# A conv layer and an attention layer on one core: main products as 64x64 tiles, attend and output on 512 columns, new orders

**Profiler page.** How to read it: one execution, slowest core, us unless ns; L and a number is a source line. 1 busy time by engine, 2 the same in 40 slices (tenths; PEclk the granted TensorE clock), 3 DMA queues, 4 the chain that set the end, 5 groups by cost and what they waited for, 6 DMA issues and landing times.

```text
span 1548.7 us, 25435 instructions
## 1 busy us (share of the span) xinstructions
PE 1502.4 (97%) x9420; PEld 825.6 (53%) x9420; DVE 893.3 (58%) x1191; ACT 757.5 (49%) x1205; POOL 282.4 (18%) x134
## 2 busy tenths in 40 slices
PE   7999999999999999999999999999999999999997
PEld 1454655546555464555546555465544655545466
DVE  1474664847557475573746648466474654747445
ACT  3554554545445554454545545454455544545442
POOL 0040310303113040120402104031030311204011
PEclk9999999999999999999999999999999999999998
DMA  8554755646466464656556566474664646656301
GB/s 232 164 202 142 239 166 183 230 139 230 144 212 230 138 233 148 210 195 184 196 153 227 165 188 217 132 248 150 192 233 144 229 141 211 219 161 218 109 0 55
DMA packets 154015, 279.01 MB, mean 180 GB/s; under 512 B 9488, under 2 KB 113424, under 8 KB 154000
## 3 DMA queue, kind: packets, MB, share of 16 engines
q1 hardware_dynamic: 154000, 278.80, 55.7%
HBM read 174.43 MB, written 104.33 MB: 180 GB/s over the span
## 4 chain that ended last, share of the span: by engine, by line
issue 77%; POOL 14%; PE 7%; DVE 1%; ACT 0%; POOLq 0%; DVEq 0%
POOL probs L1113 14%; PE ps L436 2%; PE ps L452 1%; PE ps L463 1%; PE ps L508 0%; DVE x_lo L934 0%; PE ps L479 0%; PE ps L481 0%; PE ps L480 0%; PE ps L494 0%; PE ps L541 0%; PE ps L555 0%; DVE neg_max L896 0%; PE ps L527 0%; ACT x_hi L750 0%
## 5 line engine op out<-in xcount | busy, mean ns | idle before, releaser
L1113 POOL TENSOR_TENSOR probs<-probs,row_inv 128x1024 f32<-128x1024 f32 x128 | 281.7, 2211 | 1246.5 <-DVE row_inv L902 1246.5
L436 PE MATMUL ps<-windows,w_main 128*64 128x512 f32 x2048 | 479.4, 602 | 9.1 <-DMA windows<-in_x 8.3
L709 ACT ACTIVATE hidden<-ps,columns 128x512 f32<-128x512 f32 x512 | 317.1, 689 | 239.4 <-PE ps L463 128.8
L436 PEld LDWEIGHTS ps<-windows,w_main 128*64 128x64 f32 x2048 | 130.0, 135 | 304.6 <-issue 194.7
L923 DVE TENSOR_TENSOR x_lo<-x_lo,x_hi 128x1024 fp32r<-128x1024 f32 x120 | 192.8, 1632 | 12.5 <-ACT x_hi L742 12.2
L877 DVE SCALAR_TENSOR_TENSOR x<-ps,columns,windows 128x512 f32<-128x512 f32 x128 | 96.0, 750 | 168.9 <-PE ps L463 149.4
L896 DVE TENSOR_REDUCE neg_max<-ps 128x1 f32<-128x1024 f32 x128 | 153.9, 1211 | 68.2 <-PE ps L496 66.0
L735 ACT ACTIVATE probs<-ps,neg_max 128x1024 f32<-128x1024 f32 x128 | 142.5, 1114 | 103.1 <-DVE neg_max L896 103.1
L914 DVE STREAM_TRANSPOSE probs<-probs 128x1024 f32<-128x1024 f32 x120 | 146.6, 1231 | 67.8 <-PE ps L543 56.7
L479 PE MATMUL ps<-x_hi,wp_hi 128*128 128x512 f32 x384 | 153.3, 399 | 0.0
L481 PE MATMUL ps<-x_hi,wp_lo 128*128 128x512 f32 x384 | 149.7, 390 | 0.0
(11 more groups left out here) (69 smaller groups left out, 1625.4 us busy)
## 6 DMA issues: line engine op xcount, KB each, us to landing
windows<-in_x SPq DMA_DIRECT2D x112, 562.0 KB, 7.0
rows_out<-probs SPq DMA_DIRECT2D x120, 512.0 KB, 2.7
x_lo<-rows_out SPq DMA_DIRECT2D x120, 512.0 KB, 4.8
out<-x SPq DMA_DIRECT2D x64, 512.0 KB, 3.5
windows<-in_x SPq DMA_DIRECT2D x64, 281.0 KB, 3.8
windows<-in_x SPq DMA_DIRECT2D x32, 280.8 KB, 7.2
rows_out<-g_t SPq DMA_DIRECT2D x15, 512.0 KB, 3.1
x_hi<-rows_out SPq DMA_DIRECT2D x15, 512.0 KB, 5.3
```

The costliest lines, as they stand in the source:

```text
L436: mm(ps[rows, hidden_bank(s, q), :], w_main[:, p, which, :], shifted(windows[:, w, :], unit // UNITS, half), start=True, stop=False, skip_ ...
L709: activation(hidden[:, s % 2, q, :], ps[:, hidden_bank(s, q), :], ACT.Relu, bias=b1s[:, column:column + 1]).then_inc(hidden_ready, 1)
L1113: nc.gpsimd.tensor_tensor(rows, rows, row_inv[:, e].to_broadcast([P, PIXELS]), ALU.mult).then_inc(normalized, 1)
```

**Timings so far.**

| | before |
|---|---|
| time, median of 3 runs | 1550.94 us |
| span of the profiled execution | 1548.7 us |
| TensorE busy | 1502.4 us (97%) |
| TensorE weight loads | 825.6 us (53%) |
| VectorE busy | 893.3 us (58%) |
| ScalarE busy | 757.5 us (49%) |
| GpSimd busy | 282.4 us (18%) |
| DMA: memory read, written | 174.43 MB, 104.33 MB |
| mean granted TensorE clock | 0.997 |

**Task.**

```python
# layer 0: 32 models of 16 channels; each channel with its 8 shifted copies (3x3, zero border)
padded = jnp.pad(x, ((0, 0), (0, 0), (1, 1), (1, 1)))
perception = concatenate([x] + [shift of padded for the 8 neighbours], axis=1)
per_g = perception.reshape(b, 32, 144, h, w)
hdn = relu(jnp.einsum('bmchw,mdc->bmdhw', per_g, w1) + b1)          # 144 -> 64
dx = jnp.einsum('bmdhw,mcd->bmchw', hdn, w2) + b2                   # 64 -> 16
x1 = x + dx.reshape(b, 512, h, w)
# layer 1: non-local attention over the 1024 pixels, 128 inner channels
theta, phi, g = (einsum(w, x1) + bias for each of the three)
attn = softmax(einsum('bno,bom->bnm', theta, phi), axis=-1)         # 1024 x 1024
y = einsum('bnm,bmo->bno', attn, g)
z = einsum('co,bno->bcn', w_w, y) + w_b
out = (z - bn_mean) * bn_gamma / sqrt(bn_var + 1e-5) + bn_beta + x1
```

**Patch.** The windows give way to four plain slabs of 128 channels (`windows` has 4 blocks). Each main product is cut into two halves of 64 channels; a chunk of 64 channels lies in the upper or the lower 64 partitions of a slab, and four 64x64 tiles (two row halves, two models) of a couple of pairs are issued together, first one half for both couples, then the other half behind a wait on `main_begun`. An image's slabs are loaded in 8 transfers, the top half of the pixels first. `attend` and `output` work on 512 columns, in two halves of the image. `dx` of two slots is issued in one run, with two banks and four held slots of `hidden`. The output goes to a buffer of its own, `out_half`, and is stored by halves; `g_raw`, `tp_hi`, `tp_lo`, `g_hi` and `g_lo` have buffers of their own. The orders of all engines and the banks are new. The last image keeps attends of 256 columns and has outputs of 512.

The core of the diff; the new orders of the three engines are written several to a line here.

```diff
+def main_chunk(p, which, rows_half):
+    c = first_unit(p, which) // 2
+    return c if c % 2 == rows_half else c + 1
...
-        windows = sb("windows", [P, WINDOWS, PADDED])
+        windows = sb("windows", [P, BLOCKS, PADDED])
         x1 = sb("x1", [P, BLOCKS, PIXELS])
         x1_hi = sb("x1_hi", [P, 2, BLOCKS, HALF], F32R)
         x1_lo = sb("x1_lo", [P, 2, BLOCKS, HALF], F32R)
-        hidden = sb("hidden", [P, 2, GROUP_PAIRS, HALF])
+        out_half = sb("out_half", [P, BLOCKS, HALF])
+        hidden = sb("hidden", [P, HIDDEN_HELD, GROUP_PAIRS, HALF])
...
+        def first_image(n):
+            return isinstance(n, int) and n == 0
+        def hidden_bank(n, s, q):
+            if first_image(n):
+                return FIRST_IMAGE_BANKS[(GROUP_PAIRS * s + q + 2) % 6]
+            return BESIDE_SCORES[q] if s < 2 else q
+        def dx_bank(s):
+            return 4 + s % 2
...
+        def z_bank(k):
+            return BANK_Z if k % 2 == 0 else BANK_Y
+        PROJECTIONS = [(0, TH, 6), (0, PH, 7), (0, G, 6), (1, PH, 7), (1, TH, 4), (1, G, 5)]
+        SPLIT_PROJECTIONS = [(0, TH), (0, PH), (1, PH), (1, TH)]
...
+            def load_top(n, b):
+                sp.dma_start(windows[:, b, 0:TOP], x[n, b * P:(b + 1) * P, 0:TOP]).then_inc(top_loaded[b], 16)
+            def load_rest(n, b):
+                sp.dma_start(windows[:, b, TOP:PADDED], x[n, b * P:(b + 1) * P, TOP:PADDED]).then_inc(rest_loaded[b], 16)
+            def load_image(n):
+                sp.wait_ge(x1_ready, n * SLOTS)
+                for b in range(BLOCKS):
+                    load_top(n, b)
+                for b in range(BLOCKS):
+                    load_rest(n, b)
+            def store_half(n, h):
+                sp.wait_ge(out_added, n * SLOTS + GROUPS * (h + 1))
+                sp.dma_start(out[n, :, h * HALF:(h + 1) * HALF].rearrange("(k p) n -> p k n", p=P),
+                             out_half[:, :, :]).then_inc(stored, 16)
...
+                if i == HALF_QBLOCKS:
+                    attended = sp.snap(n * 2 + 1)
+                    sp.wait_ge(y_summed, attended)
...
+            def mains(n, s):
+                half, grp = divmod(s, GROUPS)
+                awaited = set()
+                for step in range(2):
+                    for c, couple in enumerate(COUPLES):
+                        places = [(q, which, (q + step) % 2) for q in couple for which in (FIRST, SECOND)]
+                        for q, which, rows_half in places:
+                            b = main_chunk(GROUP_PAIRS * grp + q, which, rows_half) % CHUNKS // 2
+                            if s % GROUPS == 0 and b not in awaited:
+                                awaited.add(b)
+                                await_ahead(top_loaded[b] if half == 0 else rest_loaded[b], (n + 1) * 16)
+                        if step == 0:
+                            for q in couple:
+                                await_bank(n, s, q)
+                        else:
+                            await_ahead(main_begun, ((n * SLOTS + s) * len(COUPLES) + c + 1) * COUPLE_MAINS)
+                        if first_image(n):
+                            pe.wait_ge(w_main_loaded[grp], 16)
+                        for q, which, rows_half in places:
+                            p = GROUP_PAIRS * grp + q
+                            chunk = main_chunk(p, which, rows_half)
+                            rows = slice(CHUNK * rows_half, CHUNK * (rows_half + 1))
+                            product = mm(ps[HIDDEN * which:HIDDEN * (which + 1), hidden_bank(n, s, q), :],
+                                         w_main[rows, p, which, :],
+                                         shifted(windows[rows, chunk % CHUNKS // 2, :], chunk // CHUNKS, half),
+                                         start=(step == 0), stop=False, skip_group_check=True)
+                            if step == 0:
+                                product.then_inc(main_begun, 1)
+            def left(n, s):
+                half, grp = divmod(s, GROUPS)
                 for q in range(GROUP_PAIRS):
                     rows = slice(UNIT * q, UNIT * (q + 1))
                     for which in (FIRST, SECOND):
-                        unit = left[q][which]
-                        last = mm(ps[HIDDEN * which:HIDDEN * (which + 1), hidden_bank(s, q), :],
+                        unit = left_unit(GROUP_PAIRS * grp + q, which)
+                        last = mm(ps[HIDDEN * which:HIDDEN * (which + 1), hidden_bank(n, s, q), :],
                                   w_left[rows, grp, which, :],
-                                  shifted(windows[rows, plain_of(unit), :], unit // UNITS, half), start=False,
+                                  shifted(windows[rows, unit % UNITS // 4, :], unit // UNITS, half), start=False,
                                   stop=True, skip_group_check=True)
                     last.then_inc(hidden_summed, 1)
...
             def dx(n, s):
                 pe.wait_ge(hidden_ready, n * SLOT_PAIRS + (s + 1) * GROUP_PAIRS)
-                if s > 0:
-                    pe.wait_ge(x1_ready, n * SLOTS + s)
+                if s >= 2:
+                    pe.wait_ge(x1_ready, n * SLOTS + s - 1)
+                elif not first_image(n):
+                    pe.wait_ge(hidden_ready, n * SLOT_PAIRS + 2 * GROUP_PAIRS)
                 for q in range(GROUP_PAIRS):
-                    last = mm(ps[32 * q:32 * q + 32, BANK_DX, :], w2s[:, place_of(n, s) % GROUPS * GROUP_PAIRS + q, :],
-                              hidden[:, s % 2, q, :], start=True, stop=True)
+                    last = mm(ps[32 * q:32 * q + 32, dx_bank(s), :], w2s[:, s % GROUPS * GROUP_PAIRS + q, :],
+                              hidden[:, s % HIDDEN_HELD, q, :], start=True, stop=True)
                 last.then_inc(dx_summed, 1)
...
+            def attend(n, h):
+                if h == 0:
+                    pe.wait_ge(g_split, n + 1)
+                    pe.wait_ge(hidden_ready, (n + 1) * SLOT_PAIRS + GROUP_PAIRS + 1)
+                else:
+                    pe.wait_ge(out_added, n * SLOTS + GROUPS)
+                pe.wait_ge(pt_split, n * QBLOCKS + HALF_QBLOCKS * (h + 1))
+                bank = ps[:, BANK_Y, :]
+                for m in range(QBLOCKS):
+                    mm(bank, g_hi[:, m, :], pt_hi[:, m, :], start=(m == 0), stop=False)
+                    mm(bank, g_lo[:, m, :], pt_hi[:, m, :], start=False, stop=False)
+                    last = mm(bank.rearrange("p (a c) -> p a c", c=BLOCK), g_hi[:, m, :], pt_lo_squares[:, m, :, :],
+                              start=False, stop=(m == QBLOCKS - 1))
+                last.then_inc(y_summed, 1)
+            def output(n, h, k):
+                if k == 0:
+                    if h == 0:
+                        pe.wait_ge(hidden_ready, (n + 1) * SLOT_PAIRS + GROUP_PAIRS + 2)
+                    pe.wait_ge(y_rounded, n * 2 + h + 1)
+                elif k == 1:
+                    pe.wait_ge(y_split, n * 2 + h + 1)
+                else:
+                    pe.wait_ge(out_added, n * SLOTS + h * GROUPS + k - 1)
+                bank, c = ps[:, z_bank(k), :], slice(k * P, (k + 1) * P)
+                mm(bank, ww_hi[:, c], y_hi[:, :], start=True, stop=False)
+                mm(bank, ww_lo[:, c], y_hi[:, :], start=False, stop=False)
+                if k == 0:
+                    pe.wait_ge(y_split, n * 2 + h + 1)
+                mm(bank, ww_hi[:, c], y_lo[:, :], start=False, stop=True).then_inc(z_summed, 1)
+            def batch(n):            # tensor
+                project(n, 0, TH); dx(n, 6); dx(n, 7); project(n, 0, PH); project(n, 0, G); project(n, 1, PH)
+                project(n, 1, TH); scores(n, 0); scores(n, 1); project(n, 1, G); scores(n, 2); scores(n, 3); mains(n+1, 0)
+                scores(n, 4); scores(n, 5); left(n+1, 0); scores(n, 6); scores(n, 7); mains(n+1, 1); left(n+1, 1)
+                mains(n+1, 2); left(n+1, 2); dx(n+1, 0); dx(n+1, 1); mains(n+1, 3); left(n+1, 3); attend(n, 0)
+                mains(n+1, 4); output(n, 0, 0); output(n, 0, 1); left(n+1, 4); output(n, 0, 2); output(n, 0, 3)
+                mains(n+1, 5); left(n+1, 5); dx(n+1, 2); dx(n+1, 3); mains(n+1, 6); attend(n, 1); left(n+1, 6)
+                output(n, 1, 0); output(n, 1, 1); dx(n+1, 4); dx(n+1, 5); output(n, 1, 2); output(n, 1, 3); mains(n+1, 7)
+                left(n+1, 7); pe.wait_ge(out_added, n * SLOTS + SLOTS)
...
-                if q == 0 and (s > 1 or not (isinstance(n, int) and n == 0)):
-                    act.wait_ge(dx_summed, n * SLOTS + s - 1)
-                column = place_of(n, s) % GROUPS * GROUP_PAIRS + q
-                activation(hidden[:, s % 2, q, :], ps[:, hidden_bank(s, q), :], ACT.Relu,
...
+            def batch(n):            # scalar
+                bias_projection(n, 0, TH); round_x1(n, 6); bias_projection(n, 0, PH); round_x1(n, 7)
+                bias_projection(n, 0, G); bias_projection(n, 1, PH); bias_projection(n, 1, TH); exp_row(n, 0)
```

(165 more changed lines are left out.)

753 lines of the change are left out of this document (269 added, 484 removed).

**Effect.** The kernel now needs 3.9% less time.

The kernel after takes 1492.09 us, the median of 4 runs (1491.56 to 1492.43), against 1551.79 us for the kernel before, timed beside it (4 runs): a ratio of 0.961, 95% interval 0.960 to 0.962. It is faster by 59.7 us; the forecast was 26 us.

The account below looks back on a forecast made before the run. TensorE, busy for 97% of the span, was taken to bound the kernel. Savings of 3.2 us an image, 48 us over 15 images, against charges gave 1551 - 48 + 13 + 9 = 1525 us, between 1492 and 1580.

Parts of the forecast that it names:

- TensorE's own columns, switches and waits decide, not transfers: In the loop: TensorE is busy for 97% of the span, so transfers saved are worth nothing.
- the scores' waits: Scores in the loop wait 1.3 us an image for exponentials; the new order was to give 1.0 us back.
- 512 columns: Attend and output in the loop: products of 512 columns instead of 256 save 1.1 and 0.8 us an image.
- joined runs: Joining second-layer runs and fewer changes between kinds of product save perhaps 0.3 us an image.
- the charges in the loop: Costs set against the savings: 13 us for twice the instructions and waits between steps, 9 us for new waits.
- the 64x64 tiles: Main products of a slot: same streamed columns, but 0.1 us a slot charged, 13 us over 128 slots.
- new waits in the loop: Waits for held rows before attends, ReLUs releasing banks, and splits before the next projection: 0.6 us an image, 9 us.
- The other side that was named: Each 64x64 step waits for the previous to drain: 1 us a slot, 128 us, about 1630 us; chance of slower 0.20.

**Why the prediction was wrong.**

The prediction said 1525 us, 26 us faster; the kernel took 1492.09 us and was 59.7 us faster, more than twice as much. The main cause of the measured gain is the new order of the work, on TensorE and the engines that it waits for: fewer stalls behind the scores (1.9 us an image), fewer changes between kinds of product (about 1 us an image, 0.55 of it in the second layer), and a last image without its long waits (8.8 us). The wider products bring 0.4 to 0.5 us an image. 49.5 us of the span came from the loop (94.44 to 91.14 us an image), 8.8 us from the last image and 0.6 us from the first.

**Right: TensorE's own columns, switches and waits decide, not transfers.** The kernel after reads 110 MB where the kernel before read 174 MB. With that smaller traffic kept, and the order of products around the scores changed back (with ScalarE's and VectorE's handling of one projection), it took 1559.44 us, more than the kernel before. A slot of main products takes 3.59 us in both.

**Right in kind, too small: the scores' waits.** 1.0 us an image was expected back. The idle time fell from 20.9 to 4.4 us, 1.1 us an image. But a stall costs more than its idle time: a product that starts 0.23 us behind its predecessor starts 2.07 us behind it with an idle time of 1.69 us, and the next one starts another 0.34 us later instead of 0.23. With that, and one run of scores fewer, the scores gained 1.9 us an image. With four blocks of scores in a row again, by moving one slot's main products, the kernel after took 1531.01 us: 38.9 us more. "TensorEngine Tiling (Array Packing)" of the Trainium skill, section "Key Properties", says that a change of tiling mode drains TensorE; the trace agrees as far as a run's cost goes, since two runs of the second layer with 8 records take 2 x 1.00 us and one run with 16 takes 1.85 us. Where the tile shape stays 128x128, from a projection to the scores, the distance between starts stays 0.23 us; from the scores to main products it is 0.32 us.

**Too large: 512 columns.** The prediction put attend and output at 1.1 + 0.8 us an image. The traces show 0.57 + 0.30 us, and with 256 columns put back alone the kernel took 1497.33 us, 5.2 us more. The forecast had 16.8 us for both together, the trace has 17.9 us. The larger part of the miss is the ends of the runs: each takes about 0.2 us beyond its products, 1.2 us for six runs, where the prediction allowed 0.4 us. The smaller part is the spacing: the wide attend's products start every 0.233 us (three in 0.70 us), not every 0.227 us as the scores' do. Of the 0.87 us gained the width makes 0.4 to 0.5 us, and three runs fewer an image are left as the rest.

**Too small: joined runs.** 0.3 us an image was forecast; the second layer alone gained 0.55 us, 0.14 us for each of the four runs that an image has fewer. The joined run does a second thing that the prediction did not see: it covers the ReLUs that free the next slot's banks. With the joined runs taken apart again, the kernel took 1527.94 us, 35.9 us more, of which the four further runs an image explain about 9 us; TensorE then waits 0.92 us an image for ReLUs, where the joined runs leave no such wait in the loop.

**The steps that failed: the charges in the loop, and the last image.** The prediction charged 13 us for the 64x64 tiles and 9 us for new waits in the loop. With one 128x64 product in place of two 64x64 (it reads the wrong channels for half of the window, on as many columns) the kernel after took 1483.43 us, so the tiles do cost 8.7 us; 3.9 us of that lies in the first image, which gained 0.6 us all the same, and 4.1 us in the loop (0.03 us a slot and not 0.1), where it was offset by main products that stand in eight runs instead of nine: 29.01 us became 28.98 us an image. Of the new waits the loop has little: the 2.8 us for ReLUs all lie in the first image, 0.40 us before each of seven slots, and in the loop one slot of an image takes 3.80 us instead of 3.60, which is already part of the tiles' price. So 22 us were taken off a gross gain of 48 us, and the loop in fact kept 49.5 us net. That the gross gain was nearly right, 3.2 us an image against 3.31, is luck: 1.0 us too much for the 512 columns stood against 0.9 us too little for the scores and 0.25 us too little for the joined runs. The last image was left out of the sum, though its order and its outputs were changed too, and it gained 8.8 us. With its old orders put back alone the kernel after took 1501.2 us, 9.1 us more: there VectorE waited 8.8 us for sums, as before the change, instead of 3.5 us, and TensorE up to 3.2 us for a split.

**The other side that was named,** a drain in each of four rounds of tiles, 128 us, did not come about: the four rounds take 3.59 us with the wait between the steps, and by the order of issue the other couple's products run while one couple's end.

**What stays open.** How the loop's 3.30 us divide between the orders is known only from the layout of the two traces: scores 1.9, attend 0.57, second layer 0.55, output 0.30. Single edits do not give these shares. The move of the main products between the scores, done alone in the kernel before, made it 31.8 us slower (1582.4 us): there the scores' wait fell to 3.5 us, but 29.4 us of waits for ReLUs and 15.1 us for the split of g took its place. A kernel before with all engines' orders fitted to that move was not tried. Nor was any run made with the shared buffers, the banks or the overlapping windows put back alone: they may be what lets the new orders run, and what they are worth by themselves is not known.

**What to carry to other kernels.**

Where one engine is busy nearly all the time, price each piece between starts, from run to run, and count a stall with what it adds beyond its idle time; then price the code behind the loop too, as one image outside it gave 15% of the gain here. An order is worth something only with the orders of the other engines and the buffers that they release: before moving work ahead of a chain, ask which release it delays. When a forecast lists gains from rows and charges from no row, the charges are the part to doubt.

**What was not expected of the hardware.**

A stall of TensorE can cost twice, by the clock. In the last image of the kernel before, these windows (behind the length TensorE's busy time, the granted clock third from the end) show it:

```profile
1505.00:1510.00 5.00, 1.83 (x12) 1.59 (x12) 3.60 (x4) 2.36 (x3) 1.89 (x1) 0.95 0.00 0
1510.00:1515.00 5.00, 3.88 (x14) 2.87 (x14) 2.52 (x3) 2.58 (x5) 1.89 (x1) 0.50 0.01 3
```

TensorE was busy for 1.83 of 5 us, and then the granted clock was 0.50, the level of 1.2 GHz. The kernel after stays at 1.00 in all windows of its last image. With the main products moved in the kernel before, the same happened in two of the 15 images of the loop, behind waits of at most 1.9 us, and there the products of 256 columns started every 0.21 us instead of every 0.12. "TensorE: Matmul & The Clock Gate" of the Trainium skill, section "What's actually happening", says that the clock is held back unless recent activity releases it; these windows agree.

Four 64x64 tiles stream as fast as two of 128x64: 3.59 to 3.60 us for a slot in either form where no bank is awaited, with twice the instructions and a wait on a semaphore in the middle.
